# A first chunk in a row: sixteen Gram slices ahead of layer 0, and the weights' low parts on VectorE

**Profiler page.** One profiled execution on the slowest core, in us unless ns is written; L12 is line 12 of the kernel. 1 busy time (PEld: TensorE's weight loads), 2 busy tenths in 40 slices (PEclk: granted clock), 3 DMA queues, 4 the chain that ended last, 5 costly groups with the idle time before them and its releaser, 6 DMA issues.

```text
span 495.1 us, 6689 instructions
## 1 busy us (share of the span) xinstructions
PE 469.9 (95%) x2480; PEld 399.0 (81%) x2480; DVE 284.7 (57%) x487; ACT 241.4 (49%) x579; POOL 45.6 (9%) x27
## 2 busy tenths in 40 slices
PE   6999678799999999999999999999999999999996
PEld 5999567687888888788888888788888888888874
DVE  3695899767734777766615777757624633110123
ACT  3987277566663357565653357565553321110121
POOL 0436440122320000000000000000000000000000
PEclk9999889999999999999999999999999999999999
DMA  7994055477339141455245141455224100434200
GB/s 270 392 402 167 0 166 212 141 279 289 130 138 344 38 142 39 177 204 197 85 168 212 55 124 56 156 187 212 86 85 132 41 0 1 170 100 156 85 0 2
DMA packets 17456, 72.28 MB, mean 146 GB/s; under 512 B 2448, under 2 KB 2448, under 8 KB 13328
## 3 DMA queue, kind: packets, MB, share of 16 engines
q1 hardware_dynamic: 17424, 71.86, 40.6%
HBM read 63.45 MB, written 8.40 MB: 145 GB/s over the span
## 4 chain that ended last, share of the span: by engine, by line
PE 83%; DVE 9%; issue 3%; ACT 3%; DMA 1%; SPq 1%; DVEq 0%; ACTq 0%
PE work L730 16%; PE work L732 16%; PE work L731 16%; PE gps L755 9%; PE acc L730 7%; PE acc L732 7%; PE acc L731 7%; PE acc L742 2%; PE gps L742 2%; DVE pairs L589 1%; DMA xraw<-x_t 1%; DVE xs L537 1%; ACT grams L413 1%; ACT grams L429 1%; DVE featH L544 1%
## 5 line engine op out<-in xcount | busy, mean ns | idle before, releaser
L413 ACT ACTIVATE grams<-gps 32x216 f32<-32x216 f32 x384 | 131.2, 342 | 94.8 <-PE gps L755 91.3
L730 PE MATMUL work<-h1h,w1s 128*128 128x512 f32 x256 | 101.2, 395 | 0.0
L732 PE MATMUL work<-h1l,w1s 128*128 128x512 f32 x256 | 100.4, 392 | 0.0
L731 PE MATMUL work<-h1h,w1s 128*128 128x512 f32 x256 | 100.1, 391 | 0.0
L445 ACT ACTIVATE act_out<-work,bias 128x512 f32<-128x512 f32 (+1 forms) x64 | 42.3, 661 | 97.5 <-PE work L732 94.7
L755 PEld LDWEIGHTS gps<-xs 128*128 128x128 f32 x384 | 57.0, 191 | 21.1 <-issue 7.8
L755 PE MATMUL gps<-xs 128*128 128x224 f32 x384 | 59.2, 277 | 10.7 <-DVE featL L617 4.2
L626 DVE CAST h2h<-act_out 128x512 fp32r<-128x512 f32 x40 | 17.1, 427 | 79.0 <-ACT act_out L445 79.0
L555 DVE SCALAR_TENSOR_TENSOR grams<-grams 128x216 f32<-128x216 f32 x48 | 19.3, 402 | 72.2 <-ACT grams L413 72.2
L730 PE MATMUL work<-featH,w0l 126*128 126x512 f32 (+5 forms) x160 | 57.8, 362 | 0.6 <-ACT act_out L452 0.4
L732 PEld LDWEIGHTS work<-h1l,w1s 128*128 128x128 f32 x256 | 48.0, 188 | 10.6
(11 more groups left out here) (65 smaller groups left out, 559.8 us busy)
## 6 DMA issues: line engine op xcount, KB each, us to landing
xraw<-x_t SPq DMA_DIRECT2D x64, 432.0 KB, 4.9
w1s<-w_parts SPq DMA_DIRECT2D x24, 1024.0 KB, 4.8
w_parts<-w1s SPq DMA_DIRECT2D x8, 1024.0 KB, 5.7
stage<-w_t SPq DMA_DIRECT2D x8, 512.0 KB, 6.4
w0raw<-w_t SPq DMA_DIRECT2D x4, 512.0 KB, 7.2
w2raw<-w_t SPq DMA_DIRECT2D x4, 512.0 KB, 6.8
x0raw<-x_t SPq DMA_DIRECT2D x4, 256.0 KB, 4.3
w3raw<-w_t SPq DMA_DIRECT2D x1, 512.0 KB, 6.8
```

The costliest lines, as they stand in the source:

```text
L413: last = act.activation(grams2[rows, h // 2 % 2, at:at + HALF_GROUPS, :, :], src[:, :, :, q * EVEN:q * EVEN + INPUTS], ACT.Copy)
L730: pe.matmul(dst, wl, ah, start=start, stop=False)
L731: pe.matmul(dst, wh, ah, start=False, stop=False)
L732: return pe.matmul(dst, wh, al, start=False, stop=stop)
```

**Old kernel.**

- median of 3 runs: 499.39 us (498.1 to 499.6)
- the profiled execution: 496.88 us, its span 495.1 us
- TensorE busy: 469.9 us, 95%
- VectorE busy: 284.7 us, 57%
- ScalarE busy: 241.4 us, 49%
- GpSimd busy: 45.6 us, 9%
- chain that ended last: TensorE 83%, VectorE 9%, issue 3%, ScalarE 3%, DMA 1%

**Reference program.**

```python
def _L0_rec_ref(bottom_output, W0, b0, W1, b1, W2, b2, W3, b3, W4, b4):
    b = bottom_output.shape[0]                      # 2048 samples x 27 inputs x 128
    bottom_mlp_output = bottom_output[:, 0, :]
    interaction = jnp.einsum('bnd,bmd->bnm', bottom_output, bottom_output)
    interaction_flat = interaction[:, _TRIL_R, _TRIL_C]
    zero_pad = jnp.zeros((b, 1), bottom_output.dtype)
    x = jnp.concatenate([bottom_mlp_output, interaction_flat, zero_pad], axis=1)
    x = jax.nn.relu(x @ W0.T + b0)                  # 1024
    x = jax.nn.relu(x @ W1.T + b1)                  # 1024
    x = jax.nn.relu(x @ W2.T + b2)                  # 512
    x = jax.nn.relu(x @ W3.T + b3)                  # 256
    return x @ W4.T + b4                            # 1
```

**Patch.** In the first chunk all sixteen Gram slices are issued in a row, over three pairs of PSUM banks in turn, and the left half of layer 0 follows them; the last sub's turn stands ahead of left tile 4. The input queue brings the slices first, W0 in four pieces by columns after slices 5, 7, 9 and 10, then the first slices of chunk 1, W1, W2 and W3. GpSimd does the identity alone; the low parts of all weights and the zeroing of the pads go to VectorE. Two input slices of chunk 1 are converted between the left tiles, the Gram halves in chunk 0 start at steps 6, 11, 16, 21 and 26, and the last sub of chunk 1 is turned inside the first layer-0 tile of that chunk. Thirteen transposes of the identity run ahead of the first slice, and layer 4 takes the high parts before the low parts are there, its partial sums added by VectorE.

```diff
+
+        def plan(starts, gap, last):
+
+            half_at, turn_at, step = {}, {}, None
+            for h in range(HALVES):
+                step = starts[h] if h < len(starts) else step + 3
+                sub, behind = divmod(h - 1 - TURN_BEHIND, 2 * SLICES_SUB)
+                if behind == 0 and sub >= 0:
+                    turn_at[step] = sub
+                    step += gap
+                half_at[step] = h
+            turn_at[last] = SUBS - 1
+            assert sorted(turn_at.values()) == list(range(SUBS)) and max(half_at) < last <= STEPS
+            return half_at, turn_at
+
+        plans = [plan([6, 11, 16, 21, 26], 2, STEPS)] + [plan([1], 3, STEPS - 6)] * (CHUNKS - 2) + [({}, {})]
...
         LEFT, RIGHT = slice(0, CHUNK // 2), slice(CHUNK // 2, CHUNK)
-        W0_AFTER = [1, 3, 5, 7]
-        W23_AFTER = [11, 12, 13, 14, 15]
-        HI_BEHIND = 2
+        SMALL_AFTER = 8
+        W0_AFTER = [5, 7, 9, 10]
+        W0_HI_AFTER = [5, 7, 9, 11]
+        W0_LO_AT = [6, 7, 10, 11]
+        DENSE_AT = 9
+        W4_AT = 10
+        WARM = 13
         PAD_AHEAD = 2
-        TRANSPOSE_AT = SLICES_SUB + 2
-        LEFT_AT = 2 * SLICES_SUB + 4
-        LEFT_AFTER = SLICES - LEFT_AT
+        TRANSPOSE_AT = SLICES_SUB + 3
+        LAST_TURN = 4
...
         def first_banks(p):
 
-            return acc[:, 0:2, :] if p % 2 else gps[:, :, :]
+            banks = gps[:, :, :], acc[:, 0:2, :], work[:, :, :]
+            return banks[p % 3]
+
+        def banks_used(p):
+
+            return p - 3
 
...
-            load_x(0, 0)
-            sp.dma_start(w4raw[:, :, :], w4).then_inc(small_in, 16)
-            sp.dma_start(bias[:, :], biases).then_inc(small_in, 16)
-            sp.dma_start(bias4[:, :], b4.to_broadcast([P, 1])).then_inc(small_in, 16)
-            for p in range(1, SLICES):
+            for p in range(SLICES):
                 load_x(0, p)
+                if p == SMALL_AFTER:
+                    sp.dma_start(bias[:, :], biases).then_inc(small_in, 16)
+                    sp.dma_start(w4raw[:, :, :], w4).then_inc(small_in, 16)
+                    sp.dma_start(bias4[:, :], b4.to_broadcast([P, 1])).then_inc(small_in, 16)
                 if p in W0_AFTER:
                     n = W0_AFTER.index(p)
-                    sp.dma_start(w0raw[:, n, :], w0[n, :, :]).then_inc(w0_in[n], 16)
-                if p == W0_AFTER[-1] + 1:
+                    sp.dma_start(w0_piece(w0raw, n), w0_piece(w0.rearrange("k p m -> p k m"), n)).then_inc(w0_in[n], 16)
+                if p == W0_AFTER[0] + 1:
                     load_x0(0)
-                if p in W23_AFTER:
-                    n = W23_AFTER.index(p)
-                    sp.dma_start(w23(n)[0], w2[n, :, :] if n < W2_LOADS else w3).then_inc(w23_in[n], 16)
-
+
+            for p in range(2):
+                load_x(1, p)
+            for m in range(2):
+                load_w1(m)
+            for p in range(2, XSLOTS):
+                load_x(1, p)
+            for n in range(W2_LOADS):
+                sp.dma_start(w2_part(w2raw, n), w2[n, :, :]).then_inc(w2_in[n], 16)
+            sp.dma_start(w3raw[:, :], w3).then_inc(w3_in, 16)
             load_x0(1)
-            for p in range(XSLOTS):
-                load_x(1, p)
 
...
+                if c == 0:
+                    x_before_keep = {0: (4, 5), 1: (6, 7), 2: (8, 9), 3: (10, 11), 4: (12, 13), 5: (14, 15)}
+                elif more:
                     for p in range(XSLOTS, 2 * XSLOTS + 2):
                         load_x(c + 1, p)
                 for m in range(MT1):
                     if c == 0:
+                        for p in x_before_keep.get(m, ()):
+                            load_x(c + 1, p)
                         keep_w1(m)
                         if m + 2 < MT1:
...
-
-            def w1_lo(m):
-                pool.wait_ge(w_hi, REST + m + 1)
-                pool.tensor_tensor(w1s[:, m % 2, 1, :], stage[:, m % 2, :], w1s[:, m % 2, 0, :].bitcast(f32),
-                                   ALU.subtract).then_inc(w_done, 1)
-
-            for n in range(W0_LOADS):
-                pool.wait_ge(w0_hi, n + 1)
-                pool.tensor_tensor(w0l[:, n, :], w0raw[:, n, :], w0h[:, n, :].bitcast(f32), ALU.subtract)\
-                    .then_inc(w0_done, 1)
-
-            def w23_lo(n):
-                raw, hi, lo = w23(n)
-                pool.wait_ge(w_hi, n + 1)
-                pool.tensor_tensor(lo, raw, hi.bitcast(f32), ALU.subtract).then_inc(w_done, 1)
-
-            for n in range(REST - 1):
-                w23_lo(n)
-            pool.wait_ge(gram_done, 2 * SLICES)
-            for i in range(XSLOTS):
-                pool.memset(xs[:, i, :, :, INPUTS:].bitcast(f32), 0.0).then_inc(pads_done, 1)
-            w23_lo(REST - 1)
-            for m in range(MT1):
-                w1_lo(m)
 
...
             for p in range(SLICES):
                 first_from_psum(p)
                 if p >= TRANSPOSE_AT and (p - TRANSPOSE_AT) % SLICES_SUB == 0:
                     pairs_hi_part(0, (p - TRANSPOSE_AT) // SLICES_SUB, True)
-                if p - HI_BEHIND in W0_AFTER:
-                    w0_hi_part(W0_AFTER.index(p - HI_BEHIND))
-                if p >= LEFT_AT:
-                    relu_left(p - LEFT_AT)
-                if p - HI_BEHIND in W23_AFTER:
-                    w23_hi(W23_AFTER.index(p - HI_BEHIND))
-            w23_hi(REST - 2)
-            for m in range(LEFT_AFTER, MT0 - 1):
+                if p in W0_HI_AFTER:
+                    w0_hi_part(W0_HI_AFTER.index(p))
+                if p == W4_AT:
+                    act.wait_ge(small_in, 48)
+                    act.activation(w4s[:, :, 0:1], w4raw[:, :, :], ACT.Copy).then_inc(w4_hi, 1)
+            for m in range(MT0):
+                if m == LAST_TURN:
+                    pairs_hi_part(0, SUBS - 1, True)
                 relu_left(m)
-            pairs_hi_part(0, SUBS - 1, True)
-            relu_left(MT0 - 1)
-            w23_hi(REST - 1)
+                if m in (1, 5):
+                    w1_hi_part(m // 4)
...
-                        input_parts(g, p + AHEAD)
+                    ahead = AHEAD if g > 1 else AHEAD - 1
+                    if p + ahead < SLICES:
+                        input_parts(g, p + ahead)
                 else:
...
+            def w0_lo_part(n):
+                dve.wait_ge(w0_hi, n + 1)
+                dve.tensor_tensor(w0_piece(w0l, n), w0_piece(w0raw, n), w0_piece(w0h, n).bitcast(f32),
+                                  ALU.subtract).then_inc(w0_done, 1)
+
...
+            def w1_lo_part(m):
...
+            def zero_pads(i):
+                dve.wait_ge(gram_done, 2 * (SLICES - 2 * (XSLOTS - 1 - i)))
+                dve.memset(xs[:, i, :, :, INPUTS:].bitcast(f32), 0.0).then_inc(pads_done, 1)
+
...
-               .then_inc(w4_done, 1)
             for p in range(SLICES):
                 if p > TRANSPOSE_AT and (p - TRANSPOSE_AT) % SLICES_SUB == 1:
                     pairs_lo_part(0, (p - TRANSPOSE_AT) // SLICES_SUB, True)
-                if p > LEFT_AT:
-                    split_left(p - LEFT_AT - 1)
                 if p + PAD_AHEAD < SLICES:
                     pad_input(p + PAD_AHEAD)
                 if p >= SLICES_SUB and p % SLICES_SUB == 0:
                     first_pairs(p // SLICES_SUB - 1)
-                if p == LEFT_AT - 2:
+                if p in W0_LO_AT:
+                    w0_lo_part(W0_LO_AT.index(p))
+                if p == DENSE_AT:
                     dense_parts(0)
+                if p == W4_AT + 1:
+                    dve.wait_ge(w4_hi, 1)
+                    dve.tensor_tensor(w4s[:, :, 1:2], w4raw[:, :, :], w4s[:, :, 0:1].bitcast(f32), ALU.subtract)\
+                       .then_inc(w4_done, 1)
+            zero_pads(0)
+            input_parts(1, 0)
             first_pairs(SUBS - 1)
-            for m in range(LEFT_AFTER - 1, MT0 - 2):
+            pairs_lo_part(0, SUBS - 2, True)
+            for m in range(LAST_TURN - 1):
                 split_left(m)
+            zero_pads(1)
+            input_parts(1, 1)
+            split_left(LAST_TURN - 1)
             pairs_lo_part(0, SUBS - 1, True)
-            for m in range(MT0 - 2, MT0):
+            for m in range(LAST_TURN, MT0):
                 split_left(m)
-            for p in range(AHEAD):
-                input_parts(1, p)
+            w1_lo_part(0)
+            for i in range(2, XSLOTS):
+                zero_pads(i)
...
+                        if c == 0 and m == MT0 - 1:
+                            w1_lo_part(1)
...
+                    if c == 0 and m + 2 < MT1:
+                        w1_lo_part(m + 2)
+                    if c == 0 and m % 2 == 0:
+                        w2_lo_part(m // 2)
+                    if c == 0 and m == MT1 - 1:
+                        w3_lo_part()
+
...
-                ge(pe, grams_out, 2 * (p - 1))
+                ge(pe, grams_out, 2 * (banks_used(p) + 1))
...
             def layer0_left(m):
                 if m == 0:
```

(163 more changed lines are left out.)

**Estimate beforehand.** TensorE hardly pauses from about 100 us, so the gain lies earlier, where it waits for VectorE: of some 14 us on offer 9 taken, 5 left for new waits, 499.4 - 9 = 490.4; predicted 490.5 us, range 484.5 to 497.

**After the run.** The kernel now needs 2.7% less time.

The changed kernel takes 485.71 us (median of 4 runs, 484.54 to 486.89) against 499.39: 13.7 us less, a ratio of 0.973 (0.970 to 0.977). The profiled executions differ by 12.2 us in span, 495.1 against 482.9. Two of the four executions after, the profiled one among them, ran at a mean granted clock of 1.00 (484.5 and 484.7 us), the other two at 0.99 (486.7 and 486.9 us).

What follows compares the result with a forecast made beforehand.

Steps and rivals of the forecast that it cites:

- four sources of the gain: Behind the head: two slices already converted, Gram halves spaced further apart, no stretched operations, a steadier clock; 9 us together.
- 14 us on offer: Three stretches after the sixteen Gram slices: 10.8 us of idle TensorE plus 3.5 us for the granted clock of 0.86.
- the share: How much of the some 14 us on offer the change was taken to win: 9 us.
- new waits: 5 of the 14 us left for waits that the change itself brings.
- waits for padded inputs among the slices: Expected among the sixteen slices, as three pair builds and weight subtractions sit between the pads; no separate size given.
- The head gains nothing: Ahead of layer 0's right half: slices start sooner, the last pair build delays left splits; right half again near 60 us.
- pair build: VectorE work between the pads that feed the sixteen slices: three builds of 1.90 + 1.99 us each.
- looser order of chunk 1: Part of the gain behind the head: two slices already converted and Gram halves spaced further apart; no separate size.
- slower case: VectorE, 21 us more in one queue, paces slices and chunk 1's Gram halves: about 505 us; chance of slower 0.10.

**Why the prediction was right, and which of its steps were not.**

**The main cause: VectorE freed of GpSimd.** The forecast was faster, 490.5 us in a range of 484.5 to 497, and it came out 485.71, near the low end. The prediction named VectorE's operations, which stretch while GpSimd subtracts weights, as one of four sources of the gain, and gave none of them a price of its own. With only the 17 weight subtractions moved from GpSimd to VectorE in the old kernel, it took 490.07 against 499.18: 9.1 of the 13.7 us. With only these put back on GpSimd in the changed kernel, it took 503.75: without this part the rest of the change is a loss. VectorE's busy time shows the price. It was 282.7 us after, of which 17 x 1.22 = 20.7 us are the subtractions and 4 x 0.33 = 1.3 us the pads' zeroing; that leaves 260.7 us for work that took 284.7 us before. The stretches were 24 us, more than the subtractions cost on VectorE itself. They lie in casts, copies and operations with two inputs, beside GpSimd's subtractions and, for up to 1.4 us, beside its zeroing of the pads.

The Trainium skill, "SBUF — State Buffer", section "Who interferes with whom", says that VectorE and GpSimd share a port pair under an exclusive lock. A VectorE cast or copy in a two-port mode contends for it with GpSimd, and an operation with two SBUF inputs contends with a GpSimd operation that reads SBUF; one with a single input outside those modes doesn't. The traces agree: with the low parts back on GpSimd a subtraction of 0.42 us took 2.60 and a cast of 0.60 took 2.83, while a transpose begun together with a GpSimd subtraction took its usual 1.88.

**The 14 us on offer were right in kind; the share taken was not.** The prediction counted 14 us to be won in three stretches of 12.5 us after 50 us: 10.8 us of idle TensorE, and an estimated 3.5 us for a granted clock of 0.86 in two of them. These stretches now have 1.7 us of idle time and, in the profiled execution, a clock of 1.00. The step that failed is the share: the prediction took 9 of the 14 us and left 5 for new waits, and 13.7 us came. The waits for padded inputs among the slices did come, 4.8 us, and still the slices ended 2.4 us sooner.

**"The head gains nothing" failed.** The forecast had the right half of layer 0 start near 60 us in both kernels. It started at 56.1 us before and 52.5 after, and with the low parts alone moved at 50.7: of the 7.5 us by which layer 1 starts sooner there, 5.4 lie in the head. The mis-sized term is the pair build. Its copies were taken at 1.99 us, from a row that began inside a GpSimd subtraction; they take 0.66 us alone, as a third build in the old trace shows already, and three builds make that 4 us. In the old kernel's left half, too, TensorE waited 3.4 us for the pairs whose copies took 5.79 us, and the left tile behind this wait took 2.55 us (53.59 to 56.14) instead of 1.43, for most of it at the lower of TensorE's two clock levels (a mean granted clock of 0.53 from 52.3 to 55.7). The sum for the head counted neither. Both errors, the head's gain left out and too much left for new waits, lie on the same side, and so the time came out near the low end of the range.

**The looser order of chunk 1 was forecast as part of the gain; it is needed, but no run shows a gain of its own.** It means two slices of chunk 1 converted early instead of three, a later start of its Gram halves, and the turn of its last sub moved behind layer 2, into the first layer-0 tile of chunk 1. With the old order put back, the changed kernel took 495.8 us. Put into the old kernel beside the low parts, the new order brought layer 1 from 73.1 to 67.0 us, but with four halves fewer ahead of it, and the total only from 490.07 to 489.27 us, no difference that the intervals separate. Without the moved turn it was 493.93, and there this turn waited 4.1 us for its pairs.

**No run shows a net gain from the row of sixteen slices.** The old order of slices and left tiles reaches layer 1 at 67.0 us as well, once the low parts and the order of chunk 1 are as changed, and it starts the right half at 51.7 us, against 52.5. Going back to it inside the changed kernel cost 7.2 us (492.93). By the trace of one execution (490.22), the pairs' turns and W0's last subtraction come later there than in the old kernel, the first left tile holds up TensorE's queue for 2.85 us, and the last turn waits 2.89 us.

**Left out: the end.** The prediction never priced layer 4. Taking the high parts first shortens the end from 2.07 to 0.66 us, 1.4 us by the traces. The remaining 2 us or so of the 13.7 lie behind the first turn of chunk 1 by the trace; no run isolated them, so their cause stays open.

**The slower case** was VectorE pacing both the slices and the halves, 6 us lost ahead and 3 behind. That adds up to 508 us, not to the 505 that the prediction gave. Only something like its second half was seen, with the old order of chunk 1 put back: 495.8 us, enough to lose 10 us, not to fall behind the old kernel.

**What to carry to other kernels.**

Before calling an engine's row its normal time, lay the other engine's timeline beside it: a VectorE copy or subtraction that ends just behind a GpSimd operation may have waited for it, and another row of the same shape with GpSimd idle shows its own time (0.66 against 1.99 and 5.79 us here). Work moved from GpSimd to VectorE can cost VectorE nothing, if the blocked time it removes is as long (20.7 us taken on, 24 us of stretches gone). And work shifted behind a milestone must be followed to the end: in the old kernel with the low parts moved, the new order started layer 1 5.5 us sooner and ended the kernel 3.9 us later, and with the last turn shifted as well 6 us sooner at layer 1 became 0.8 us at the end.

**What the runs showed of the hardware that was not expected.**

The same subtraction of 128x1024 took 2.4 to 3.2 us on GpSimd and 1.22 us on VectorE, 1.9 to 2.6 times as long. The Trainium skill, "GPSIMD Engine Reference", section "3.1 Elementwise — side-by-side cycle accounting", puts an fp32 addition of two tensors at about twice VectorE's time, and the trace agrees or is above it. Beside three back-to-back subtractions on GpSimd, three VectorE operations in turn took 8.5 us in all (2.83 + 3.15 + 2.52); alone they take 0.60 + 1.06 + 0.38 = 2.0 us. Zeroing on GpSimd stretched copies of VectorE from about 0.2 to 1.43 and 1.48 us, but two weight subtractions of VectorE beside such zeroing kept 2.35 us together.
